# Routed expert tiles in level order with counted scatters, in one ring through both passes

## The diff under test

- The front part works in groups of 4, 4, 8, 8 and 8 tiles.
- The tiles of a pass come in order of level: first the first 128 rows of each expert, then the second 128 of each, and so on. VectorE works out, for each tile, its first row, its expert and how many scatters of the round before must have landed; TensorE turns these columns into one row of a table, from which the engines read registers.
- GpSimd counts landed scatters in `committed` (three behind its issue; the last three are waited for by themselves), and SyncE loads a tile when the count that this tile needs is reached. z is loaded the same way, step by step, and stored as before.
- Both passes use one ring of 16 row buffers, and rows are changed in place in it; place and weights are words of the row itself, so that the copies of `place` and of the weights go away.
- Four attention steps run before pass 0, as before; the other four lie inside the passes, in pieces from items 2, 16, 32 and 48 on. In pass 0 the copy of w1 moves from ScalarE to VectorE. GpSimd's gate steps are 1, 4 and 6 instead of 0, 2 and 4.

The diff, cut to its core (it touches most of the kernel; removed lines are mostly left out):

```diff
 STEPS = TILES // ST
 K = 2
 REG = TOKENS + P
 ROWS = (E + 1) * REG
-EXPERT_TILES = TILES - 1 + E
-RING = 8
-PER_LOAD = 20
-NORM_V = (5, 2, 2, 2)
-BEFORE = 4
-BETWEEN = 5
+ITEMS = TILES - 1 + E
+RING = 16
+HALF = P // K
+GROUPS = ((0, 4), (4, 4), (8, 8), (16, 8), (24, 8))
+BATCHES = ((0, 1), (1, 2), (2, 3), (3, 5))
+NORM_V = (2, 1, 2, 2, 2)
 WARM_START = 14
-WARM_GATE = 4
-POOL_GATES = (0, 2, 4)
 GATE_N = 64
-GATE_FROM = 6
-LN_GROUPS = ((0, 1), (1, 2), (2, GROUPS))
-TABLE = 48
+AHEAD = 4
+BESIDE = {4: 2, 5: 16, 6: 32, 7: 48}
+POOL_GATES = (1, 4, 6)
+LATE = 3
+STAGE_SAID = TILES - LATE
+PASS_SAID = ITEMS - LATE
+STAGE_LAST = 16 * (TILES // 4)
+PASS_LAST = tuple(16 * len(range((k * ITEMS + PASS_SAID) % RING, (k + 1) * ITEMS, RING)) for k in range(K))
 W1_COLS = H + 2
-ROW1 = P + 4
-ROW2 = 2 * P + 2
-NOWHERE = 1.0e6
+META = 4
...
+        def scatter_landed(eng, n):
+            eng.wait_ge(sent[n % RING], 16 * (n // RING + 1))
+        def last_landed(eng, k, value):
+            for t in range(LATE):
+                if k == 0:
+                    eng.wait_ge(scattered[(STAGE_SAID + t) % 4], value)
+                else:
+                    eng.wait_ge(sent[(k * ITEMS - LATE + t) % RING], value)
+        def beside(n):
+            for m, first in BESIDE.items():
+                for piece, lag in (("q", 0), ("qw", 1), ("v", 2), ("prod", 4), ("y", 6), ("y_copy", 7), ("s", 8),
+                                   ("s_add", 9)):
+                    if n == first + lag:
+                        yield piece, m
...
+            for k in range(K):
+                src, first, width = (rows1_dram, 0, ROW1) if k == 0 else (rows2_dram, 2, ROW2)
+                sp.wait_ge(table_done, 1)
+                for t in range(ITEMS):
+                    n = k * ITEMS + t
+                    if t % CHUNK == 0:
+                        row_of = row_entries(sp, k, t, CHUNK)
+                        need_of = need_entries(sp, k, t, CHUNK)
+                        last_of = last_entries(sp, k, t, CHUNK)
+                    if t == 0:
+                        sp.wait_ge(pads1 if k == 0 else pads2, 16 * (E + 1))
+                    if n >= RING:
+                        scatter_landed(sp, n - RING)
+                    sp.wait_ge(committed, need_of[t % CHUNK])
+                    last_landed(sp, k, last_of[t % CHUNK])
+                    sp.dma_start(row[n % RING][:, first:first + width], src[bass.ds(row_of[t % CHUNK], P), :])\
+                        .then_inc(rows_in[n % RING], 16)
+                    if n == RING - 1:
+                        for at in entries(sp, pad_at, E, E, 0, E * REG):
+                            sp.dma_start(rows2_dram[bass.ds(at, P), :].bitcast(I32), pad2[:, :]).then_inc(pads2, 16)
+            sp.wait_ge(z_need_done, 1)
+            need_of = bounded(sp, z_need, 0, STEPS, 1, STAGE_SAID + K * PASS_SAID)
+            last_of = bounded(sp, z_need, STEPS, STEPS, 1, STAGE_LAST)
+            for m in range(STEPS):
+                sp.wait_ge(committed, need_of[m])
+                last_landed(sp, K, last_of[m])
+                sp.dma_start(by_tile(cols(z, m * ST, ST), ST), z_v[:, m * ST:(m + 1) * ST, :]).then_inc(z_in[m], 16)
+            for m in range(STEPS):
+                sp.wait_ge(gated[m], 2)
+                sp.dma_start(out_v[:, m * ST:(m + 1) * ST, :], by_tile(cols(z, m * ST, ST), ST))\
                     .then_inc(out_stored, 16)
             sp.wait_ge(out_stored, 16 * STEPS)
+            sp.wait_ge(committed, STAGE_SAID + K * PASS_SAID)
...
         def _(pool):
             pool.memset(ones[:, :], 1.0).then_inc(zeroed, 1)
             pool.memset(gw[:, :], 0.0).then_inc(zeroed, 1)
             pool.memset(eps_col[:, :], EPS).then_inc(zeroed, 1)
+            for g, (first, n) in enumerate(GROUPS):
                 pool.wait_ge(meta_done, g + 1)
+                for t in range(first, first + n):
+                    if t >= LATE:
+                        pool.wait_ge(scattered[(t - LATE) % 4], 16 * ((t - LATE) // 4 + 1))
+                        pool.sem_inc(committed, 1)
                     pool.indirect_dma_start(
+                        out=rows1_dram[:, :], out_offset=bass.IndirectOffsetOnAxis(ap=slots[:, t, 0:1], axis=0),
+                        in_=rows[:, t, :], in_offset=None)\
+                        .then_inc(scattered[t % 4], 16)
+            for n in range(N):
+                k, t = divmod(n, ITEMS)
+                dst, first, width, at, last = ((rows2_dram, 2, ROW2, 1, ROWS - 1) if k == 0 else
+                                               (z_dram, META, P, 3, TOKENS - 1))
+                if t >= LATE:
+                    scatter_landed(pool, n - LATE)
+                    pool.sem_inc(committed, 1)
+                pool.wait_ge(row_done, n + 1)
+                pool.indirect_dma_start(
+                    out=dst[:, :],
+                    out_offset=bass.IndirectOffsetOnAxis(ap=row[n % RING][:, at:at + 1].bitcast(I32), axis=0),
+                    in_=row[n % RING][:, first:first + width], in_offset=None,
+                    bounds_check=last, oob_is_err=False)\
+                    .then_inc(sent[n % RING], 16)
+            for m in POOL_GATES:
+                gate_step(pool, m)
...
+            pe.wait_ge(att_in, 16 * 6)
+            q_of(0)
+            v_of(0)
+            haar_of(4, 12)
+            haar_of(5, 13)
+            ranks(4)
+            haar_of(6, 14)
+            haar_of(7, 15)
+            q_of(1)
+            y_of(0)
+            v_of(1)
+            s_of(0)
+            q_of(2)
+            pe.wait_ge(cols_done, 1)
+            pe.wait_ge(logits_sbuf, len(GROUPS))
+            for c in range(4):
+                mm = pe.matmul(ps_lg[0:1, c * P:(c + 1) * P], table_cols[:, c:c + 1], ident[:, :],
+                               start=True, stop=True)
+            mm.then_inc(table_psum, 1)
+            for m in range(2, AHEAD):
+                y_of(m - 1)
+                v_of(m)
+                s_of(m - 1)
+                if m + 1 < AHEAD:
+                    q_of(m + 1)
+            y_of(AHEAD - 1)
+            s_of(AHEAD - 1)
             pe.wait_ge(b_loaded, 16)
...
+            pe.wait_ge(x_copied, 2 * STEPS)
+            pe.wait_ge(prod_done, AHEAD)
+            for k in range(K):
+                begin, end = k * ITEMS, (k + 1) * ITEMS
+                expert_of = expert_entries(pe, k, 0, ITEMS)
+                turned(begin)
+                turned(begin + 1)
+                for n in range(begin, end):
+                    layer1(n)
+                    if n + 2 < end:
+                        turned(n + 2)
+                    if n > begin:
+                        layer2(n - 1, expert_of)
+                    for piece, m in beside(n):
+                        if piece == "q":
+                            q_of(m)
+                        elif piece == "v":
+                            v_of(m)
+                        elif piece == "y":
+                            y_of(m)
+                        elif piece == "s":
+                            s_of(m)
+                layer2(end - 1, expert_of)
...
+            def copy_w1(n):
+                act.wait_ge(hid_sbuf, n - 3)
+                act.activation(w1[n % 4][:, :], w1_all[:, bass.ds(expert_of[n - ITEMS] * W1_COLS, W1_COLS)], ACT.Copy)\
+                    .then_inc(w1_act, 1)
...
+            def place_entries():
+                table_next(dve.tensor_tensor(counts[:, :], upto[:, TILES - 1, :], region, ALU.subtract))
                 table_next(dve.tensor_scalar(counts_i[:, :], counts[:, :], float(P - 1), None, ALU.add))
...
+            def first_needs():
+                source, far = col[0:HALF, 6:7], col[0:HALF, 7:8]
+                dve.tensor_scalar(table_cols[0:HALF, 2:3], source, 1.0, float(STAGE_SAID), ALU.add, ALU.min)
+                table_next(dve.tensor_scalar(far, source, float(STAGE_SAID - 1), float(STAGE_LAST), ALU.is_gt, ALU.mult))
+                dve.tensor_scalar(table_cols[0:HALF, 3:4], far, 16.0, None, ALU.max)
...
+                up = upto[HALF:P, :, 0:E]
+                table_next(dve.tensor_scalar(hit[HALF:P, :], iota_i[HALF:P, :], source, None, ALU.is_equal))
+                table_next(dve.tensor_tensor(spread_e[HALF:P], up.rearrange("p t e -> p e t"),
+                                             hit[HALF:P, None, :].to_broadcast([HALF, E, TILES]), ALU.mult))
...
+                dve.tensor_scalar(table_cols[HALF:P, 2:3], need, float(PASS_SAID), float(STAGE_SAID), ALU.min, ALU.add)
+                table_next(dve.tensor_scalar(far, need, float(PASS_SAID), float(PASS_LAST[0]), ALU.is_gt, ALU.mult))
+                dve.tensor_scalar(table_cols[HALF:P, 3:4], far, 16.0, None, ALU.max).then_inc(cols_done, 1)
+            def turn_table():
+                dve.wait_ge(table_psum, 1)
+                dve.tensor_copy(table[:, :], ps_lg[0:1, 0:4 * P]).then_inc(table_done, 1)
...
+            place_entries()
+            first_needs()
+            second_needs()
```

(222 more changed lines are left out.)

1007 lines of the change are left out of this document (427 added, 580 removed).

## The computation

```python
def ffn(xn):                                  # 4096 tokens, D = 128, E = 8, H = 256
    gate_weights = softmax(xn @ gate_W + gate_b)
    topk_vals, topk_idx = top_k(gate_weights, 2)
    eo1 = expert[topk_idx[0]](xn)             # relu(x @ W1 + b1) @ W2 + b2
    eo2 = expert[topk_idx[1]](xn + 0.5 * eo1)
    return layer_norm(xn + topk_vals[0] * eo1 + topk_vals[1] * eo2) * ln_gamma + ln_beta
...
xn = layernorm(x)
s = attention(xn)      # q and v, 3-level Haar transform of both, product, inverse transform, W_out
return x + s * silu(ffn(xn))
```

## The kernel as it stood

| what | value |
|---|---|
| median of 3 runs | 210.46 us |
| the profiled execution's own time | 211.34 us |
| span of its trace | 209.1 us |
| mean granted TensorE clock | 0.853 |
| PE busy | 169.2 us (81%) |
| ScalarE (ACT) busy | 135.7 us (65%) |
| VectorE (DVE) busy | 133.0 us (64%) |
| GpSimd (POOL) busy | 118.2 us (57%) |
| DMA moved | 27.76 MB, 133 GB/s |
| chain that ended last | PE 34%, DVE 27%, DMA 12%, issue 11%, POOL 9%, ACT 3% |

### One profiled run, no edit

One profiled execution on the slowest core, in us unless ns is written; L12 is line 12 of the kernel. 1 busy time (PEld: TensorE's weight loads), 2 busy tenths in 40 slices (PEclk: granted clock), 3 DMA queues, 4 the chain that ended last, 5 costly groups with the idle time before them and its releaser, 6 DMA issues.

```text
span 209.1 us, 4834 instructions
## 1 busy us (share of the span) xinstructions
PE 169.2 (81%) x1134; PEld 140.4 (67%) x1134; DVE 133.0 (64%) x731; ACT 135.7 (65%) x454; POOL 118.2 (57%) x124
## 2 busy tenths in 40 slices
PE   6749698999974999999994929999989997953600
PEld 2348677966634999999993509999979996430300
DVE  1979958265843466666753021999989999416780
ACT  2484682136443999999994316999989995707500
POOL 1000777777760377777777700277777777727620
PEclk9955965569997899999998585999999999995855
DMA  6999211115954265665633034365655531029751
GB/s 181 293 262 252 88 55 58 52 54 158 198 111 90 64 162 155 169 150 141 164 123 108 7 85 119 85 178 157 163 162 148 158 91 52 14 60 313 231 150 50
DMA packets 34881, 27.76 MB, mean 133 GB/s; under 512 B 5638, under 2 KB 32147, under 8 KB 34854
## 3 DMA queue, kind: packets, MB, share of 16 engines
q1 hardware_dynamic: 29750, 18.41, 35.5%
q0 software_dynamic: 4144, 8.50, 12.1%
q10 hardware_dynamic: 960, 0.55, 0.9%
HBM read 15.05 MB, written 13.77 MB: 138 GB/s over the span
## 4 chain that ended last, share of the span: by engine, by line
PE 34%; DVE 27%; DMA 12%; issue 11%; POOL 9%; ACT 3%; SPq 1%; DVEq 0%; POOLq 0%; ACTq 0%
PE bank L578 10%; PE bank L588 9%; PE bank L465 5%; DMA row_in<-rows 4%; DVE st L1025 4%; POOL rows L422 4%; DVE res L1020 4%; DVE row_out L1043 3%; POOL z_by_token L432 3%; PE bank L571 3%; POOL rows L432 2%; DMA rows<-row_out,place 2%; DVE stats L800 2%; DVE top_at L833 2%; DMA x<-in_query 2%
## 5 line engine op out<-in xcount | busy, mean ns | idle before, releaser
L741 ACT ACTIVATE hid<-bank,w 128x128 f32<-128x128 f32 x156 | 51.2, 398 | 4.4 <-PE bank L578 3.7
L578 PE MATMUL bank<-et,w 128*128 128x128 f32 x312 | 53.8, 297 | 0.0
L432 POOL DMA_INDIRECT z_by_token<-row_out,place x39 | 38.9, 997 | 25.2 <-DVE row_out L1043 18.5
L588 PE MATMUL bank<-w_sb,hid 128*128 x312 | 50.2, 284 | 0.2 <-ACT hid L741 0.2
L432 POOL DMA_INDIRECT rows<-row_out,place x39 | 37.9, 973 | 20.9 <-DVE row_out L1005 14.2
L422 POOL DMA_INDIRECT rows<-rows,slot x32 | 31.7, 989 | 28.4 <-DVE slot L873 19.6
L578 PEld LDWEIGHTS bank<-et,w 128*128 128x128 f32 x312 | 43.3, 201 | 0.9
L588 PEld LDWEIGHTS bank<-w_sb,hid 128*128 128x128 f32 x312 | 42.1, 196 | 1.6 <-issue 0.9
L732 ACT ACTIVATE w<-w_all 128x258 f32 x78 | 35.5, 454 | 5.3 <-issue 5.3
L571 PE MATMUL bank<-consts_sb,row_in 128*128 128x128 f32 x78 | 22.8, 293 | 9.1 <-DMA row_in<-rows 8.9
L734 ACT ACTIVATE et<-bank 128x128 f32<-128x128 f32 x78 | 24.1, 309 | 5.9 <-PE bank L571 5.9
(11 more groups left out here) (109 smaller groups left out, 293.7 us busy)
## 6 DMA issues: line engine op xcount, KB each, us to landing
row_in<-rows SPq DMA_DIRECT2D x39, 129.0 KB, 2.3
row_in<-rows SPq DMA_DIRECT2D x39, 66.0 KB, 2.0
z<-z_by_token SPq DMA_DIRECT2D x8, 256.0 KB, 5.0
out<-z SPq DMA_DIRECT2D x8, 256.0 KB, 2.2
x<-in_query SPq DMA_DIRECT2D x3, 512.0 KB, 7.5
rows<-pad_sb SPq DMA_DIRECT2D x9, 129.0 KB, 4.4
w_all<-in_w SPq DMA_DIRECT2D x1, 1024.0 KB, 8.8
rows<-row_out,place POOLq DMA_INDIRECT x39
```

Of the source, the lines that this page charges most:

```text
L432: pool.indirect_dma_start(out=dst[:, :], out_offset=bass.IndirectOffsetOnAxis(ap=place[j][:, 0:1], axis=0), in_=row_out[j][:, 0:width], in ...
L578: mm = pe.matmul(cols(ps_h[j % 2], c), cols(w1[j % 4], c), et[j % 2][:, :], start=True, stop=True)
L588: pe.matmul(o, cols(hid[j % 2], c), w2[:, bass.ds(expert * 2 * P + c * P, P)], start=(c == 0), stop=False)
L741: ins = act.activation(cols(hid[j % 2], c), cols(ps_h[j % 2], c), ACT.Relu, bias=w1[j % 4][:, H + c:H + c + 1])
```

## Expected

GpSimd's scatters and TensorE were taken to bound the passes: first scatter at 77 us, 100 us of scatters and 3 of waiting to 180, then a 16 us tail, span 196. Predicted time 197 us, range 189 to 206.

## Measured

Run time went up by 22.4%.

The changed kernel takes 257.14 us (median of 4 runs, 256.55 to 257.88); the kernel before took 210.28 us beside it. The ratio is 1.2236, with a 95% interval of 1.2171 to 1.2301: it is slower by 22%, where 197 us was forecast.

A forecast was written before the change was run, and what follows sets the result against it.

The forecast's parts named there:

- from the first scatter on, GpSimd and TensorE bound the two passes: Both passes: GpSimd 78 x 1.28 = 100 us, TensorE also bounding, 3 us of mutual waiting; last scatter at 180 us.
- with four attention steps inside the passes TensorE needs about as long as GpSimd: TensorE in the passes: 78 tiles at 1.11 us, 87 us, plus 14 to 16 us for four attention steps.
- the first scatter of pass 0 comes at 77 us: Start of pass 0: 38 dependent VectorE table steps, about 9 us, then three attention steps; first scatter 6 us later.
- the standstill between the passes goes: GpSimd's idle gap from 119.5 to 134.1 us: removed, since tiles ordered by level need early scatters only.
- from the last scatter to the end it takes 16 us: Tail: landing, last z load and three GpSimd gate steps, estimated at 16 us instead of 25.5.
- The strongest case against it: Between passes: in-order loads wait behind a small expert's first tile, standstill returns; about 212 us; slower overall given 0.09.

## Afterwards

### Why the prediction was wrong

**The main cause.** The kernel went from 210.3 to 257.1 us, where 197 was forecast, and the main cause is SyncE's own work between the tiles' loads. To know how many scatters a tile waits for, SyncE loads 13 counts and 13 more values from a table every 13 tiles, with a third load for row addresses, and asserts 26 of them (checks their bounds) one at a time. That takes 10 to 16 us, in which no tile is loaded, and 16 row buffers do not cover it. With waits on constants instead the kernel took 239.0 us; with the same constants and the loads and asserts left in, 263.8 (one run). So the loads and asserts cost 24.8 us, about half of the 46.9 that the kernel lost, and the counted waits that they pay for gain 6.7 (263.8 against 257.1). The second loss is the start, which came 23.3 us later than before.

In span the forecast was 196 us and the trace showed 255.6. Of the difference, 39.9 us lie between the first scatter of pass 0 and the last of pass 1, 17.2 in the start and 2.5 behind the last scatter. Point by point:

- Forecast: from the first scatter on, GpSimd and TensorE bound the two passes, which take 103 us. This is the step that failed. It priced GpSimd (1.28 us a tile) and TensorE (1.11 us a tile and the attention) and put SyncE, which had 1% of the chain before, at nothing. From the first scatter to the last, 142.9 us went by. SyncE spent 8 us issuing 13 tiles and 10 to 16 us loading and asserting before each 13, which is 1.4 to 1.8 us a tile, more than either of the engines that were priced. The trace of the changed kernel said so before any experiment: its chain has 30% on SyncE's queue against 1%, and the tiles' loads waited for scatters for 6.2 us in all. The loads stood in the diff and register loads stood in the old trace; they were not counted.
- Forecast: with four attention steps inside the passes TensorE needs about as long as GpSimd, 100 us, and the two wait for each other for 3. Too small even without the loads. With constant waits the passes took 54.3 and 56.2 us, 110.5 together, 12.4 more than the 48.6 and 49.5 of the kernel before. In pass 0 that fits the attention: TensorE was busy for 51.0 of 54.3 us, 5.5 more than before, and the pass was 5.7 longer. Moving three more steps inside added 10.4 us, 3.5 each, so attention inside the passes is paid for. In pass 1 TensorE was busy for 43.2 of 56.2 us, less than the 47.4 before, so its time does not explain the 6.7 us there. GpSimd waited 9.2 us in that pass for earlier scatters to land, since the change lets only three be in flight and the old kernel had no such limit; the forecast put nothing for it. No run tried that limit or the order of the tiles by itself, so what makes pass 1 longer stays open.
- Forecast: the first scatter of pass 0 comes at 77 us, 6 later than before. It came at 94.2, against 70.9 before. Of these 23.3 us, 10.5 were lost before the last group had its slots (56.7 instead of 46.2 us), where the forecast had no term, and 12.8 behind that, where it had 6: the table came 13.5 us after the slots (9 were put down for its steps), and 24.0 us passed from there to the scatter, with 3.7 of VectorE's register loads, three attention steps, TensorE's register loads and the first tile. Taking the three steps away from there shortened the way from the table to the scatter by 14.2 us, so the queue behind the table is real, yet the kernel took 237.9 us, hardly less than 239.0, since the steps had to be paid inside the passes. Changing the order of the rank products alone gained nothing (257.1 us), while moving attention work behind the last group brought the slots 3.6 us forward, in spite of a lower TensorE clock. The traces suggest how the 10.5 us divide: at the granted clock of the kernel before (0.65 between 21 and 46 us; 0.66 with constant waits and the same front) the slots were 7.2 us late, and the other 3.3 came with a clock of 0.57. No run changed the clock alone, so this is not shown.
- Forecast: the standstill between the passes goes. Half right: 7.6 us stay of 14.6. With waits by constants and the loads kept it was 15.0, so the counted waits do shorten it.
- Forecast: from the last scatter to the end it takes 16 us instead of 25.5. Right in kind: 18.5 us. Loading z by steps and keeping attention out of the tail are together worth 7 us, in every kernel that was tried.
- The strongest case against it: a small expert's first tile needs nearly the last scatters, the loads behind it wait, and the standstill comes back. This did not happen: the standstill fell, and tiles hardly waited for scatters. The result came out slower for a reason that was neither in the forecast's sum nor in this one.

Added up from the traces: the start +23.3, the passes +37.2 (24.8 of them went when the waits became constants and the loads fell away; of the 12.4 that stayed, the 5.7 of pass 0 fit the attention, and the 6.7 of pass 1 are open), the standstill -7.0, the tail -7.0: +46.5 us of span.

The Trainium skill, on its page "Runtime: NRT & Kernel Launch", section "Instruction fetch mechanics", puts a register load at about 200 ns a register. Here, with the table in SBUF, the row loads of four of the six lots of 13 agree with it (2.67 to 2.80 us, 205 to 215 ns a value), and those of two do not (0.99 and 1.11 us, 76 and 86 ns a value), so the measurement decides.

### What to carry to other kernels

An engine that only issues DMAs has a price per item like any other: before making its waits depend on data, count its register loads and checks per item from the trace, and compare them with the bottleneck's time per item (here 1.4 to 1.8 us against 1.28). A finer wait is worth at most the standstill that it removes, here 7 of 14.6 us; where a constant can stand in for it, with two loads per pass, it comes cheaper, as 239.0 us against 257.1 shows; even so this kernel stayed slower than the one before (210 us). Work taken from a tail or a gap is only hidden where the engine that does it is idle: look where that engine's time goes in the stretch that receives it.

### What the runs showed of the hardware

- A register load of 13 values on SyncE took 0.96 to 1.11 us where it began with the first entry of a pass (at 70 to 77 and at 142 to 149 us), and 2.66 to 3.06 us where it began 13 or 26 entries further on. With constant waits, loads of 20 values from the first entry of a pass and of 19 values from the 21st took 1.36 to 1.81 us. That the place of the first entry is the reason was not tried by itself.
- A bounds check of one loaded value is two short instructions (147 and 18 ns) but not cheap as a series: 26 of them, one every 0.25 us, are 6.5 us for each 13 tiles.
- TensorE's granted clock was 0.92 and 0.86 in the passes of the changed kernel, where it was busy for 55.5 of 67.1 and 47.2 of 68.2 us and waited for rows between, and 1.00 and 0.94 with constant waits (51.0 of 54.3 and 43.2 of 56.2 us busy). The two kernels differ in SyncE's loads and waits alone, so the lower clock came with the slow loads here and was not what set them off.
